# A two-layer graph kernel whose turned edge attributes pass from layer 1 to layer 2 through a scratch table in DRAM

## The chip, the cores and the metric

The kernel runs on one core of a Trainium2 chip. The metric is device time in microseconds (us), from the first to the last instruction of one execution, and what is compared are medians of several executions.

## The reference

Two rounds of message passing over 400,000 edges and 12,500 nodes of 96 features, each edge with 32 attributes. Both rounds read the same attributes.

```python
def _egnn_conv(x, src, dst, edge_attr, W_msg, W_edge, W_root, b):
    msg = x[src] @ W_msg + edge_attr @ W_edge
    agg = jax.ops.segment_max(msg, dst, num_segments=x.shape[0])
    agg = jnp.where(jnp.isneginf(agg), 0.0, agg)
    return agg + x @ W_root + b
...
h = jnp.maximum(_layernorm(x, axis=-1), 0.0)
c1 = leaky_relu(_egnn_conv(h, src, dst, edge_attr, W1_msg, W1_edge, W1_root, b1))
c2 = leaky_relu(_egnn_conv(c1, src, dst, edge_attr, W2_msg, W2_edge, W2_root, b2))
return x + c2
```

Everything is float32. The edges arrive sorted by `dst`.

## The kernel before

Each of the 128 partitions holds 3125 consecutive edges. They are worked through in 125 chunks of T = 25 edges per partition ("columns"), in a ring of RING = 3 buffers. The loop body of every engine is written out for three chunks and runs 41 times in each layer. After layer 1 a pass over the nodes makes the table of messages of layer 2.

For each chunk of an edge pass:

- GpSimd (POOL) gathers ready messages `x[src] @ W_msg`, one indirect DMA of 128 rows for each of 22 columns (22 or 23 in layer 1), from `msg_table` into `rows` (L445).
- The messages of the other columns are computed from `feat_t`, the turned features that lie in SBUF. `pick` (L270 to L288) copies one feature column per edge into `pick_t`. ScalarE (ACT) does 256 such copies per chunk (two columns of 128 edges), VectorE (DVE) 128 in the chunks that gather 22 columns. The address of each copy stands in a register, so before every 8 copies the engine's own instruction stream loads 8 registers from the tile `picks` in SBUF (L276). It asks for two batches of 8 ahead of the one that it copies.
- The attributes `attr` (128 x 800 values, L346) are turned: `turn_attr` on TensorE makes 7 transposes into the PSUM banks `turn_a` and `turn_b` (L579), and ScalarE copies these into `attr_t` (`attr_out`, L772 to L775), one chunk ahead, between the last pick of one chunk and the first of the next.
- TensorE adds up attributes times `w_blocks` (L606), gathered rows (L609) and picked columns times `w_msg` (L616), seven groups of up to four columns (`msg_ready` counts them).
- VectorE keeps the running maximum along the columns in `run` (L1034, one instruction per column). SyncE (SP) stores `run` to `run_rows` (L350), 1200 KB per chunk.
- In layer 1 VectorE and TensorE also count the edges of each node (L1005, L1008, L567).

The order of SyncE's queue is written by hand. For each chunk slot: `ids_loads` (the source ids, then the addresses of the picks, which wait for ScalarE's and VectorE's picks of three chunks before), `attr_loads` (waits for the turns of three chunks before), `edge_store` (waits for VectorE's last column of three chunks before). So all of them are let go around the moment when ScalarE ends its picks of a chunk.

Of the kernel before, what the change touches and what calls it, by code (L numbers as in the profile page):

```python
# [90 lines left out]
def halves(tg, word):  # L91

    return [h for h in range(2) if FROM + 2 * word + h >= tg]
# [20 lines left out]
def build(nc, x, src, dst, edge_attr, w_msg, w_edge, w_root, bias, out):  # L115
    with ExitStack() as ctx:
# [9 lines left out]
        def sems(name, n):  # L126
            return [sem(f"{name}{i}") for i in range(n)]

        pick_table = nc.dram_tensor("pick_table", (P, CHUNKS * 2 * WORDS), I32).ap()  # L130
        msg_table = [nc.dram_tensor(f"msg_table{l}", (N, D), F32).ap() for l in range(2)]
        run_rows = nc.dram_tensor("run_rows", (ROWS, D), F32).ap()
# [109 lines left out]
        class EdgePhase:  # L242

            def __init__(s, name, layer):
                s.tg = POOL_COLUMNS[layer]
                s.by_act, s.by_dve = ([len(halves(tg, w)) for tg in s.tg] for w in (ACT_WORD, DVE_WORD))
                s.attr_loaded, s.ids_loaded = sems(name + "_attr_loaded", RING), sems(name + "_ids_loaded", RING)
                s.picks_loaded = sems(name + "_picks_loaded", RING)
# [61 lines left out]
        def _(sp):  # L310
# [32 lines left out]
            def attr_loads(ph, i, c):  # L343

                wait_slot(sp, ph.turned, 2 * (RING * (i - 1) + c + 1))
                sp.dma_start(attr[:, c, :], attr_chunks[:, RING * i + c, :]).then_inc(ph.attr_loaded[c], 16)  # L346

# [5 lines left out]
            def edge_pass(ph):  # L353
                for c in range(RING):
                    attr_loads(ph, 0, c)
                def step(i, slots):
                    for c in range(slots):
                        ids_loads(ph, i, c)
                        attr_loads(ph, i, c)
                        edge_store(ph, i - 1, c)  # L360

                with sp.Fori(1, FULL) as i:
                    step(i, RING)
                step(FULL, LEFT)
                for c in range(LEFT, RING):
                    edge_store(ph, FULL - 1, c)
                for c in range(LAST):
                    edge_store(ph, FULL, c)

                edge_store(ph, FULL, LAST, 0, TAIL)  # L370
                edge_store(ph, FULL, LAST, TAIL, T)
# [21 lines left out]
            for c in range(RING):  # L393
                ids_loads(edges[1], 0, c)
            edge_pass(edges[1])
            for b in range(NR):
# [99 lines left out]
        def _(pe):  # L496
# [74 lines left out]
            def edge_pass(ph, layer):  # L571
# [12 lines left out]
                def step(i, slots=RING, last=False):  # L584
                    for c in range(slots):
                        k = RING * i + c
                        if not (last and c == LAST):
                            turn_attr(*((i, c + 1) if c + 1 < RING else (i + 1, 0)))
                        if layer == 0 and not (last and c == LAST):
                            histogram(k)  # L590

                        pe.wait_ge(ph.copied, 3 * (k + 1))
                        one_by_one = last and c == LAST
# [26 lines left out]

                turn_attr(0, 0)
                step(0)
# [41 lines left out]
        def _(act):  # L664
# [102 lines left out]
            def edge_pass(ph, turned, setup=None):  # L767
                def attr_out(k, c):

                    wait_slot(act, ph.msg_ready, NQ * (k - RING + 1))  # L770
                    act.wait_ge(ph.turned, 2 * k + 1)
                    act.copy(attr_t[:, c, 0:4 * P], turn_a[:, 0:4 * P]).then_inc(ph.copied, 1)  # L772
# [5 lines left out]
                def step(i, slots=RING, last=False):  # L778
                    for c in range(slots):
# [5 lines left out]
                        if ph.by_act[c]:  # L785
# [4 lines left out]
                            pick(act, act.copy, c, ACT_WORD, halves(ph.tg[c], ACT_WORD)).then_inc(ph.picked_by_act, 1)  # L790
                        if not (last and c == LAST):
                            attr_out(k + 1, (c + 1) % RING)

                act.wait_ge(turned, NT * NG)
                if setup is not None:
                    setup()
                attr_out(0, 0)
                step(0)
# [309 lines left out]
```

## Time and profile before

| | us |
|---|---|
| median of 3 executions | 7679.55 (7671.68 to 7683.21) |
| the profiled execution | 7676.54, span 7674.8 |
| ScalarE busy | 6533.6 (85%) |
| GpSimd busy | 5470.7 (71%) |
| VectorE busy | 4772.7 (62%) |
| TensorE busy | 3937.7 (51%) |

The first chunk of layer 1 starts at about 120 us and the last ends at 3724; layer 2 runs from 3885 to 7524. In the profile, PE is TensorE, and PEld its weight loads. A group's row has the summed busy time, the mean of one instruction in ns, and behind the second bar the idle time of the engine just before those instructions, with what ended it; "issue" there means that the profile shows nothing that the engine waited for. Mean times of overlapped instructions exceed their spacing: ScalarE's picks last 187 ns each and follow each other every 97 ns or less.

### The profile page before, as it was taken

What the parts mean: (1) busy time and instruction counts of PE and PEld (TensorE: products, weight loads), DVE (VectorE), ACT (ScalarE), POOL (GpSimd) and SP (SyncE); (2) the same over time, 40 slices, a digit from 0 to 9 for tenths busy, and PEclk for the clock granted to TensorE, in tenths of its full rate; (3) what the DMA queues carried; (4) which work ended last, traced back from release to release, by engine and by line L of the source; (5) the groups of instructions that cost most, each with busy time, mean ns of one, the idle gap of its engine ahead of it and who ended that gap; (6) DMA issues with size and microseconds to landing.
All of it is one profiled execution on the core that took longest, in us unless ns stands there. A gap on an engine that the chain in (4) does not pass through costs nothing.

```text
span 7674.8 us, 163386 instructions
## 1 busy us (share of the span) xinstructions
PE 3937.7 (51%) x13800; PEld 2628.7 (34%) x13800; DVE 4772.7 (62%) x33848; ACT 6533.6 (85%) x65142; POOL 5470.7 (71%) x5795
## 2 busy tenths in 40 slices
PE   5555555555555555555644445454445454545443
PEld 4333333333333333333532223332323232323233
DVE  6777766667666766677446655555555555555553
ACT  5898988988989888889579888888888888888882
POOL 5777777777777777777477777777677777677765
PEclk9676777777767677676566666666666666666665
DMA  3333333333333333333233333333333333333333
GB/s 114 101 93 101 96 98 100 91 99 100 91 100 93 98 100 95 96 99 92 73 83 101 101 101 93 101 93 99 90 98 97 92 99 90 98 90 99 90 94 89
DMA packets 438444, 734.32 MB, mean 96 GB/s; under 512 B 268129, under 2 KB 281013, under 8 KB 405189
## 3 DMA queue, kind: packets, MB, share of 16 engines
q0 software_dynamic: 183840, 282.75, 17.7%
q1 hardware_dynamic: 243592, 423.22, 17.1%
q10 hardware_dynamic: 9756, 17.95, 0.7%
q14 instruction: 1241, 10.16, 0.5%
q8 instruction: 15, 0.25, 0.0%
HBM read 401.44 MB, written 322.05 MB: 94 GB/s over the span
## 4 chain that ended last, share of the span: by engine, by line
ACT 61%; issue 13%; ACTq 9%; POOL 6%; DVE 6%; PE 3%; DVEq 1%; DMA 1%; POOLq 0%; SPq 0%
ACT pick_t L285 59%; ACTq L276 9%; POOL rows L445 4%; DVE pick_t L285 3%; POOL node_in L477 2%; DVE run L1034 2%; ACT attr_t L772 1%; DVEq L276 1%; PE bank L606 1%; DVE hot L1008 1%; PE bank L609 1%; PE bank L522 1%; ACT attr_t L774 0%; ACT attr_t L775 0%; PE bank L616 0%
## 5 line engine op out<-in xcount | busy, mean ns | idle before, releaser
L285 ACT COPY pick_t<-feat_t 96x1 f32 x64000 | 6212.1, 187 | 698.8 <-issue 650.7
L445 POOL DMA_INDIRECT rows<-msg_table,ids x5541 | 5240.4, 946 | 1956.9 <-issue 1675.5
L606 PE MATMUL bank<-w_blocks,attr_t 128*128 128x384 f32 (+1 forms) x3500 | 1849.4, 619 | 2063.6 <-DVE run L1034 1640.7
L285 DVE COPY pick_t<-feat_t 96x1 f32 x26752 | 1905.5, 141 | 1452.4 <-issue 1444.6
L1034 DVE SCALAR_TENSOR_TENSOR run<-run,pen,bank 128x96 f32<-128x96 f32 x6250 | 1965.4, 314 | 995.2 <-PE bank L616 512.4
L606 PEld LDWEIGHTS bank<-w_blocks,attr_t 128*128 128x128 f32 (+1 forms) x3500 | 822.6, 256 | 2629.1 <-DVE run L1034 1789.4
L609 PE MATMUL bank<-rows,ident 128*128 128x384 f32 (+2 forms) x3000 | 1425.7, 564 | 0.0
L609 PEld LDWEIGHTS bank<-rows,ident 128*128 128x128 f32 x3000 | 741.9, 247 | 615.5 <-issue 392.4
L567 PE MATMUL spare_bank<-hot 128*125 128x100 bf16 x3125 | 363.0, 308 | 984.1 <-DVE hot L1008 984.1
L567 PEld LDWEIGHTS spare_bank<-hot 128*125 128x125 bf16 x3125 | 342.6, 228 | 1028.8 <-DVE hot L1008 1028.8
L616 PE MATMUL bank<-w_msg,pick_t 96*128 96x96 f32 x1418 | 354.0, 352 | 503.1 <-ACT pick_t L285 503.1
L1005 DVE TENSOR_TENSOR hot<-iota_bank,node_p 128x3125 bf16<-128x3125 f32 x125 | 426.3, 3411 | 178.4 <-issue 175.9
L616 PEld LDWEIGHTS bank<-w_msg,pick_t 96*128 96x128 f32 x1418 | 282.4, 243 | 573.3 <-ACT pick_t L285 541.7
L1008 DVE TENSOR_TENSOR hot<-iota_bank,node_j 128x2500 bf16<-128x2500 f32 x125 | 344.0, 2752 | 0.0
L477 POOL DMA_INDIRECT node_in<-run_rows,end_ids x200 | 196.2, 981 | 68.3 <-issue 54.5
L579 PE MATMUL turn_a<-ident,attr 128*128 128x128 f32 x1000 | 205.9, 344 | 2.5 <-ACT attr_t L775 1.4
L772 ACT COPY attr_t<-turn_a 128x512 f32<-128x512 f32 x250 | 143.3, 573 | 43.8 <-PE turn_a L579 43.8
L579 PE MATMUL turn_b<-ident,attr 128*128 128x128 f32 x750 | 169.3, 350 | 0.0
L579 PEld LDWEIGHTS turn_a<-ident,attr 128*128 128x128 f32 x1000 | 164.6, 192 | 3.9 <-issue 2.3
L903 DVE TENSOR_TENSOR node_in<-node_in,bank 125x480 f32<-125x480 f32 x40 | 26.2, 654 | 203.1 <-DMA node_in<-run_rows,end_ids 199.5
L533 PE MATMUL bank<-w_root,feat_t 97*125 97x96 f32 x400 | 100.2, 437 | 79.5 <-DVE node_in L903 79.5
L783 ACT COPY pen<-penalty 128x25 f32 (+1 forms) x250 | 52.2, 209 | 85.4 <-DVE run L1034 82.1
(98 smaller groups left out, 941.9 us busy)
## 6 DMA issues: line engine op xcount, KB each, us to landing
run_rows<-run SPq DMA_DIRECT2D x248, 1200.0 KB
attr<-in_edge_attr SPq DMA_DIRECT2D x250, 400.0 KB, 4.7
rows<-msg_table,ids POOLq DMA_INDIRECT x5541, 2.5
msg_table<-msg_out ACTq DMA_DIRECT2D x40, 234.4 KB
out<-msg_out ACTq DMA_DIRECT2D x20, 234.4 KB
rows<-in_x SPq DMA_DIRECT2D x20, 210.0 KB
msg_out<-in_x SPq DMA_DIRECT2D x20, 210.0 KB
ids<-in_src SPq DMA_DIRECT2D x250, 12.5 KB
```

Source lines behind the costliest of these rows:

```text
L276: engine.load(addresses, picks_by_column[0:1, c, 2 * word + h, at:at + LOADED])
L285: ins = copy(pick_t[:, c, to:to + 1], feat_bytes[:, bass.ds(address - feat_at, 4)].bitcast(F32))
L445: pool.indirect_dma_start(out=rows[:, c, t * D:(t + 1) * D], out_offset=None, in_=table, in_offset=bass.IndirectOffsetOnAxis(ap=ids[:, c, ...
L477: pool.indirect_dma_start(out=node_in[:, b, j * D:(j + 1) * D], out_offset=None, in_=run_rows, in_offset=bass.IndirectOffsetOnAxis(ap=end_ ...
L567: mm = pe.matmul(spare_bank[0:NP, 0:NODES], hot_p[:, t, :], hot_j[:, t, :], start=(t == 0), stop=(t == T - 1))
L579: tr = pe.transpose(into[0:n * DE, (g % 4) * P:(g % 4 + 1) * P], attr[:, c, t * DE:(t + n) * DE], ident[:, :])
L606: pe.matmul(to, attr_t[0:n * DE, c, g * P:(g + 1) * P], w_blocks[layer][0:n * DE, 0:n * D], start=True, stop=False)
L609: mm = pe.matmul(to[:, 0:rest * D], ident[:, :], rows[:, c, t * D:(t + rest) * D], start=False, stop=(t + n <= tg))
L616: mm = pe.matmul(to[:, (u - t) * D:(u - t + 1) * D], pick_t[:, c, (u - FROM) * P:(u - FROM + 1) * P], w_msgs[layer][:, :], start=False, st ...
L1005: dve.tensor_tensor(hot_p, iota_bank[:, 0:NP].unsqueeze(1).to_broadcast([P, T, NP]), node_p[:, bass.ds(T * k, T)].unsqueeze(2).to_broadcas ...
L1008: dve.tensor_tensor(hot_j, iota_bank[:, 0:NODES].unsqueeze(1).to_broadcast([P, T, NODES]), node_j[:, bass.ds(T * k, T)].unsqueeze(2).to_br ...
L1034: dve.scalar_tensor_tensor(out=run[:, c, t * D:(t + 1) * D], in0=was, scalar=pen[:, c, t:t + 1], in1=bank[BANK_OF[g]][:, s * D:(s + 1) * D ...
```

## The change

Layer 1 turns and copies the attributes as before, and SyncE then also stores each chunk of `attr_t` to two scratch tables in DRAM: 128 x 768 values and a tail of 32 x 128 values. Layer 2 loads `attr_t` from them and has no `turn_attr` and no `attr_out`. The load of layer 2 waits for `msg_ready` of three chunks before, where that of layer 1 waits for `turned`. In layer 1 `attr_out` has a further wait, for the store of the slot that it overwrites.

```diff
             def attr_loads(ph, i, c):
 
-                wait_slot(sp, ph.turned, 2 * (RING * (i - 1) + c + 1))
-                sp.dma_start(attr[:, c, :], attr_chunks[:, RING * i + c, :]).then_inc(ph.attr_loaded[c], 16)
+                k = RING * i + c
+                if ph is edges[0]:
+                    wait_slot(sp, ph.turned, 2 * (k - RING + 1))
+                    sp.dma_start(attr[:, c, :], attr_chunks[:, k, :]).then_inc(ph.attr_loaded[c], 16)
+                    return
+                wait_slot(sp, ph.msg_ready, NQ * (k - RING + 1))
+                sp.dma_start(attr_t[:, c, 0:(NQ - 1) * P], turned_table[k, :, :]).then_inc(ph.attr_loaded[c], 16)
+                sp.dma_start(attr_t[0:DE, c, (NQ - 1) * P:NQ * P], turned_tails[k, :, :]).then_inc(ph.attr_loaded[c], 16)
+
+            def attr_saves(ph, i, c):
+
+                if ph is not edges[0]:
+                    return
+                k = RING * i + c
+                sp.wait_ge(ph.copied, 3 * (k + 1))
+                sp.dma_start(turned_table[k, :, :], attr_t[:, c, 0:(NQ - 1) * P]).then_inc(ph.saved[c], 16)
+                sp.dma_start(turned_tails[k, :, :], attr_t[0:DE, c, (NQ - 1) * P:NQ * P]).then_inc(ph.saved[c], 16)
...
                     for c in range(slots):
                         ids_loads(ph, i, c)
                         attr_loads(ph, i, c)
+                        attr_saves(ph, i - 1 + (c + 1) // RING, (c + 1) % RING)
                         edge_store(ph, i - 1, c)
...
-                        if not (last and c == LAST):
+                        if layer == 0 and not (last and c == LAST):
                             turn_attr(*((i, c + 1) if c + 1 < RING else (i + 1, 0)))
...
-                        pe.wait_ge(ph.copied, 3 * (k + 1))
+                        if layer == 0:
+                            pe.wait_ge(ph.copied, 3 * (k + 1))
+                        else:
+                            pe.wait_ge(ph.attr_loaded[c], 32 * (i + 1))
...
                     wait_slot(act, ph.msg_ready, NQ * (k - RING + 1))
+                    wait_slot(act, ph.saved[c], 32 * i)
                     act.wait_ge(ph.turned, 2 * k + 1)
...
-                        if not (last and c == LAST):
-                            attr_out(k + 1, (c + 1) % RING)
+                        if ph is edges[0] and not (last and c == LAST):
+                            attr_out(i + (c + 1) // RING, (c + 1) % RING)
```

Below, SyncE's queue in the loop of layer 1, the slot of one chunk (ISA and REGISTER_ALU rows are waits and sums on registers; `edge0_` stands for layer 1), before:

```order
L331 DMA ids<-in_src 128x25
L88 REGISTER_ALU
L88 REGISTER_ALU [waits edge0_picked_by_act]
L340 ISA [waits edge0_picked_by_dve]
L340 DMA picks<-pick_table 1x512x1
L88 REGISTER_ALU
L346 ISA [waits edge0_turned]
L346 DMA attr<-in_edge_attr 128x800
L349 ISA
L350 ISA [waits edge0_columns]
L350 DMA run_rows<-run 128x2400
```

and of the change:

```order
L343 DMA picks<-pick_table 1x512x1
L88 ISA
L351 ISA [waits edge0_turned]
L351 DMA attr<-in_edge_attr 128x800
L362 ISA
L363 ISA [waits edge0_copied]
L363 DMA turned_table<-attr_t 128x768
L364 ISA
L364 DMA turned_tails<-attr_t 32x128
L367 ISA
L368 ISA [waits edge0_columns]
L368 DMA run_rows<-run 128x2400
```

Two stores of the turned attributes now stand between the load of `attr` and the store of `run`.

ScalarE's queue in the loop of layer 2, from the last picks of one chunk to the first of the next, before:

```order
L285 COPY pick_t<-feat_t 96x1 x16
L88 ISA
L771 ISA [waits edge1_msg_ready]
L772 COPY attr_t<-turn_a 128x512 [waits edge1_turned]
L773 REGISTER_ALU
L774 COPY attr_t<-turn_b 128x256 [waits edge1_turned]
L775 COPY attr_t<-turn_b 32x128
L88 REGISTER_ALU
L783 ISA [waits edge1_columns]
L783 COPY pen<-penalty 128x25
L276 TENSOR_LOAD picks [waits edge1_msg_ready,edge1_picks_loaded1]
```

and of the change:

```order
L288 COPY pick_t<-feat_t 96x1 x16
L88 ISA
L815 ISA [waits edge1_columns]
L815 COPY pen<-penalty 128x25
L88 REGISTER_ALU
L279 TENSOR_LOAD picks [waits edge1_msg_ready,edge1_picks_loaded1]
```

Nine rows between the picks and the register load have become four: the three copies are gone, and with them two waits and sums.

## Rows read from the trace of the kernel before

**Rows 1.** the page: span, and busy time by engine.

```profile
span 7674.8 us, 163386 instructions
...
PE 3937.7 (51%) x13800; PEld 2628.7 (34%) x13800; DVE 4772.7 (62%) x33848; ACT 6533.6 (85%) x65142; POOL 5470.7 (71%) x5795
```

**Rows 2.** stretches: busy (instructions) of PE, PEld, DVE, ACT, POOL; PEclk; DMA share; GB/s.

```profile
300.00:3700.00 3400.00, 1839.08 (x7472) 1243.39 (x7473) 2358.04 (x13416) 3047.22 (x30650) 2480.58 (x2630) 0.71 0.37 96
4000.00:7520.00 3520.00, 1711.74 (x4733) 1061.50 (x4734) 2059.11 (x18554) 3114.70 (x31376) 2510.76 (x2661) 0.67 0.36 95
```

**Rows 3.** the chain of waits, 4700 to 7500, by line.

```profile
by line: ACT pick_t L285 74.6%; ACTq L276 11.6%; issue 10.4%; ACT attr_t L772 1.5%; ACT attr_t L774 0.6%; ACT attr_t L775 0.5%; DVE run L1034 0.2%; PE bank L616 0.2%; ACT pen L783 0.2%; ACTq L799 0.1%; PE bank L606 0.0%; ACTq L788 0.0%; ACT
```

**Rows 4.** groups of layer 2, 4000 to 7520.

```profile
L285 ACT COPY pick_t<-feat_t 96x1 f32 x30896 | 2997.6, 187 | 361.8 <-issue 337.2 <-PE bank L609 13.0 <-PE bank L616 1.2
L445 POOL DMA_INDIRECT rows<-msg_table,ids x2661 | 2510.8, 944 | 959.8 <-issue 795.6 <-PE bank L616 164.2
...
L616 PE MATMUL bank<-w_msg,pick_t 96*128 96x96 f32 x726 | 192.8, 361 | 245.1 <-ACT pick_t L285 245.1
...
L772 ACT COPY attr_t<-turn_a 128x512 f32<-128x512 f32 x120 | 68.8, 573 | 0.0
```

**Rows 5.** timeline, end of one layer-2 chunk, ScalarE and SyncE.

```profile
5032.72 0.57 ACT L772 COPY attr_t<-turn_a 128x512 f32<-128x512 f32 x1
...
5033.62 0.21 ACT L783 COPY pen<-penalty 128x25 f32 x1
...
5034.10 0.74 SPq L346 DMA_DIRECT2D attr<-in_edge_attr  x1
...
5035.62 0.36 SPq L350 DMA_DIRECT2D run_rows<-run  x1
...
5039.05 0.84 ACT L285 COPY pick_t<-feat_t 96x1 f32 x8 [1.41 <-issue]
...
5040.75 1.42 ACT L285 COPY pick_t<-feat_t 96x1 f32 x14 [0.85 <-issue]
```

**Rows 6.** register loads, a quiet stretch of layer 2, 5012 to 5030.

```profile
L276 ACTq TENSOR_LOAD <-picks x24: 536/542/548, 5011.8 to 5029.9; - x24
```

**Rows 7.** register loads over that chunk's end, 5030.5 to 5032.7.

```profile
L276 ACTq TENSOR_LOAD <-picks x2: 543/546/549, 5030.7 to 5032.3; - x2
```

**Rows 8.** register loads under that chunk's store, 5036.9 to 5041.

```profile
L276 ACTq TENSOR_LOAD <-picks x3: 547/1477/2032, 5037.0 to 5040.9; - x3
```

**Rows 9.** groups, layer 1, 300 to 3700: ScalarE's picks.

```profile
L285 ACT COPY pick_t<-feat_t 96x1 f32 x30178 | 2931.9, 187 | 312.8 <-issue 291.7
```

**Rows 10.** timeline, one layer-1 chunk, SyncE and ScalarE.

```profile
2142.11 0.58 SPq L346 DMA_DIRECT2D attr<-in_edge_attr  x1
...
2144.65 0.36 SPq L350 DMA_DIRECT2D run_rows<-run  x1
...
2147.51 0.84 ACT L285 COPY pick_t<-feat_t 96x1 f32 x8 [1.11 <-issue]
```

**Rows 11.** register loads, layer 1, before that store (2142 to 2144.7).

```profile
L276 ACTq TENSOR_LOAD <-picks x3: 542/543/576, 2142.5 to 2144.0; - x3
```

**Rows 12.** register loads, layer 1, under that store (2144.7 to 2149.2).

```profile
L276 ACTq TENSOR_LOAD <-picks x4: 542/932/1731, 2144.8 to 2149.1; - x4
```

**Rows 13.** busy time by microsecond; the columns are those of rows 2.

```profile
2143.00:2144.00 1.00, 0.51 (x5) 0.23 (x3) 0.90 (x4) 1.00 (x11) 0.44 (x1) 1.00 0.78 79
2144.00:2145.00 1.00, 0.00 (x0) 0.00 (x0) 0.96 (x4) 1.00 (x12) 0.69 (x2) 1.00 0.95 262
...
2147.00:2148.00 1.00, 0.00 (x0) 0.00 (x0) 1.00 (x2) 0.49 (x6) 0.71 (x1) 0.88 1.17 442
5013.00:5014.00 1.00, 0.00 (x0) 0.00 (x0) 0.57 (x8) 1.00 (x12) 0.69 (x2) 1.00 0.14 30
```

**Rows 14.** DMA issues: KB each, us to landing.

```profile
run_rows<-run SPq DMA_DIRECT2D x248, 1200.0 KB
attr<-in_edge_attr SPq DMA_DIRECT2D x250, 400.0 KB, 4.7
```

More of the change, by code:

```diff
@@ L130, in build @@
         pick_table = nc.dram_tensor("pick_table", (P, CHUNKS * 2 * WORDS), I32).ap()
+        turned_table = nc.dram_tensor("turned_table", (CHUNKS, P, (NQ - 1) * P), F32).ap()
+        turned_tails = nc.dram_tensor("turned_tails", (CHUNKS, DE, P), F32).ap()
         msg_table = [nc.dram_tensor(f"msg_table{l}", (N, D), F32).ap() for l in range(2)]
@@ L246, in __init__ @@
                 s.by_act, s.by_dve = ([len(halves(tg, w)) for tg in s.tg] for w in (ACT_WORD, DVE_WORD))
+                s.saved = sems(name + "_saved", RING)
                 s.attr_loaded, s.ids_loaded = sems(name + "_attr_loaded", RING), sems(name + "_ids_loaded", RING)
@@ L355, in edge_pass @@
                     attr_loads(ph, 0, c)
+                attr_saves(ph, 0, 0)
                 def step(i, slots):
@@ L365, in edge_pass @@
                 for c in range(LEFT, RING):
+                    attr_saves(ph, FULL - 1 + (c + 1) // RING, (c + 1) % RING)
                     edge_store(ph, FULL - 1, c)
                 for c in range(LAST):
+                    attr_saves(ph, FULL, c + 1)
                     edge_store(ph, FULL, c)
@@ L394, in _ @@
                 ids_loads(edges[1], 0, c)
+            sp.wait_ge(edges[0].msg_ready, NQ * CHUNKS)
+            for c in range(RING):
+                sp.wait_ge(edges[0].saved[c], 32 * (FULL + (c < LEFT)))
             edge_pass(edges[1])
@@ L619, in step @@
                             mm.then_inc(ph.msg_ready, 1)
-                turn_attr(0, 0)
+                if layer == 0:
+                    turn_attr(0, 0)
                 step(0)
@@ L767, in edge_pass, with attr_out @@
             def edge_pass(ph, turned, setup=None):
-                def attr_out(k, c):
+                def attr_out(i, c):
+                    k = RING * i + c
                     wait_slot(act, ph.msg_ready, NQ * (k - RING + 1))
+                    wait_slot(act, ph.saved[c], 32 * i)
                     act.wait_ge(ph.turned, 2 * k + 1)
@@ L796, in edge_pass @@
                     setup()
-                attr_out(0, 0)
+                if ph is edges[0]:
+                    attr_out(0, 0)
                 step(0)
```

## The prediction, made before the changed kernel ran

> **What bounds the kernel now.** I first read the page for the engines' shares [rows 1], then the two edge layers by themselves, as they are 94% of the span [rows 2]. A chunk is 256 picks on ScalarE, so the groups give the period of a chunk: in layer 2 30896 / 256 = 120.7 chunks in 3520 us, 29.2 us each [rows 4]; in layer 1 30178 / 256 = 117.9 chunks in 3400 us, 28.8 us each [rows 9].
>
> ScalarE sets that period. The chain of waits of layer 2 is its picks (74.6%), its register loads L276 (11.6%) and "issue" (10.4%) [rows 3]. TensorE waits for ScalarE's picks, 245 us before L616, and GpSimd waits 164 us for a buffer (L616 again) [rows 4]. GpSimd's own work is 2510.8 + 795.6 = 3306 us, 27.4 us a chunk: it is second, 1.8 us behind. VectorE is busy 2059 of 3520 us in layer 2 and 2358 of 3400 in layer 1 [rows 2].
>
> Within ScalarE the reader should look one level deeper, because it decides what a removed copy is worth. Each batch of 8 picks needs a register load of 543 ns in the instruction stream. In a quiet stretch 24 loads start between 5011.8 and 5029.9, one every 18.1 / 23 = 0.787 us [rows 6], and 8 picks take 8 x 97 = 0.776 us of the datapath (2997.6 / 30896 = 97 ns each [rows 4]). So the stream and the datapath run at nearly the same pace and the stream is a hair slower. At the end of a chunk the first register load for the next chunk starts at 5032.3 [rows 7], while the copy of the turned attributes starts only at 5032.72 [rows 5]: the stream has gone past the copies before they execute. They fill datapath time under which the stream loads its next registers.
>
> The idle time of ScalarE is 361.8 us in layer 2 [rows 4], 3.0 us a chunk, and 312.8 us in layer 1 [rows 9], 2.65 us a chunk. It sits where SyncE's transfers run. After the store of `run` is issued at 5035.62, ScalarE idles 1.41 and 0.85 us [rows 5], its register loads take up to 2032 ns and three of them start within 3.9 us, one every 1.95 us [rows 8]. In layer 1 the loads under a store take up to 1731 ns, four starts in 4.3 us, one every 1.43 us [rows 12]. Before that store, while the load of `attr` was moving (issued at 2142.11 [rows 10]; DMA share 0.78 in the microsecond from 2143 [rows 13]), they took 542 to 576 ns [rows 11]. So what slows them is a store out of SBUF, or one that is queued behind a load.
>
> **The change, part by part.**
>
> *Layer 1, the added stores.* 400 KB per chunk, as much as `attr` has, beside 1200 KB of `run` [rows 14]. The busiest microsecond of a store moves 442 GB/s with the gathers in it [rows 13]; with about 400 for the store, 409,600 bytes take 1.0 us, and I allow 1.2 for packets a third as long. Under a store ScalarE's stream loses 1 - 0.787 / 1.43 = 45% (layer 1) to 1 - 0.787 / 1.95 = 60% (layer 2) of its pace: 0.45 to 0.72 us a chunk. I take 0.55.
>
> *Layer 1, their place.* They are issued right behind the load of `attr`, so its tail now has a store queued behind it. Layer 2 shows that already: there the store follows the load's issue by 1.5 us [rows 5], in the shown chunk of layer 1 by 2.5 us [rows 10], and the idle time is 3.0 against 2.65 us. I take the difference, 0.35 us; the bounds are 0 and 0.7 (1.2 us at 60%). The store of `run` itself is issued at most 0.7 us later, and the ids behind it too; both are needed two chunks on, so I cost this at nothing. If that cover were gone, VectorE would wait for its buffer, up to 2 us a chunk.
>
> *Layer 1, the added wait* in front of the copies is one more instruction of the stream. By the next paragraph such a one takes about 0.06 us; I take 0.1 with its register sum, bounds 0 and 0.15. The semaphore itself was met two chunks before.
>
> Sum for layer 1: 0.55 + 0.35 + 0.1 = 1.0 us a chunk, bounds 0.45 and 1.55; over 124 chunks +124 us (+56 to +192). GpSimd there needs (2480.58 busy [rows 2] plus 0.3 us a gather) / 117.9 = 27.7 us, so ScalarE stays the bound and nothing absorbs the delay.
>
> *Layer 2, the copies.* Two ends. If the datapath counted, the saving would be the 0.90 us from the start of L772 to that of L783 [rows 5]. If the stream counts, only its own time for the removed instructions goes. From its last load of a chunk to the first of the next pass 5032.3 - 5030.7 = 1.6 us [rows 7]; 0.54 are the load and 2 x 0.24 the handing out of 16 picks (0.787 - 0.543 for 8), which leaves 0.57 us for nine instructions, of which five go: 0.32 us. Since every chunk meets a store in which the datapath runs dry (the 1.41 and 0.85 us [rows 5]), any lead of the datapath is lost there and the stream decides. I take 0.4 us, near that end; over 124 chunks -50 us (-30 to -112), and -2 us at the layer's start, where the first turn and copies go.
>
> *Layer 2, transfers.* 400 KB are loaded as before, in two pieces. The load now waits for TensorE's last group instead of the turns and is issued 1 us later, just ahead of the store of `run`. A load alone is harmless [rows 11], so this may move ScalarE's idle time by 0.2 us either way; I take 0. It lands two chunks before it is used.
>
> *Layer 2, TensorE* loses seven transposes a chunk. It waits for ScalarE at L616 [rows 4], so they are worth nothing.
>
> Sum: 7676.5 (the profiled execution) + 124 - 52 = 7749. The median of the executions lies 3 us above the profiled one, which gives 7752; I say 7750. Less than 0.2%, 15 us, is about what a measurement of this kernel cannot tell from no change.
>
> **The rivals.**
>
> *The transfers are hidden and the copies count in full (faster).* Then layer 1 costs only the wait, +12 us, and layer 2 gives 0.90 x 124 + 2 = 114 us: 7578. For it: DMA is busy only 37% of the time [rows 2]. Against it: the 1731 and 2032 ns loads [rows 8, 12]. The Trainium skill has this rule (SBUF — State Buffer, "SBUF: two separate sides"): engine ports and DMA ports are disjoint, so a DMA cannot slow a compute operation. By that rule the forecast would be this rival's 7578. A register load is no compute operation, and the rows put its slowing beside the stores. Chance 0.05.
>
> *The stores cost their mean and the copies most of theirs (faster).* Layer 1's idle time grows in step with the bytes, 2.65 x 400 / 1600 = 0.66 at most, 0.45 at the low bound, with no earlier start: +56 to +75 us; layer 2 gives 0.75 to 0.9: -95 to -114. That is 7640 to 7660. It decides from the point where the datapath keeps its lead through the store. Chance 0.09.
>
> *They cancel.* Layer 1 +0.6 and layer 2 -0.55 us a chunk: 7665 to 7695. Chance 0.12.
>
> *VectorE becomes the bound of layer 1 (much slower).* Its own register loads also run under the stores, and it has 1042 us of idle time over 117.9 chunks there, 8.8 us each [rows 2]; part of it is its own loads. It would need over 4 us more per chunk before it sets the pace; then 7850 and up. Chance 0.05.
>
> **How the numbers follow.** The forecast, slower by 0.2% to 1.7% (7695 to 7810), has 0.69, the last rival 0.05, cancelling 0.12, the two faster ones 0.14. The range from 7675 to 7805 leaves out the faster rivals and the far end above; the likeliest case's own range is 7705 to 7800. Slower 0.74, same 0.12, faster 0.14.
>
> **What would show it.** Right: in layer 1 ScalarE's idle time before the picks rises from 2.65 to about 3.6 us a chunk and the period to 29.8; in layer 2 the copies are gone, the idle time rises by about half a microsecond, because the loads that they covered are bare, and the period falls only to 28.8. Wrong: an idle time in layer 1 that stays (the stores are free), a layer-2 period near 28.3 (the copies counted in full), or TensorE and GpSimd rows that no longer wait for ScalarE in layer 1.

## The result and the profile after

| | before | after |
|---|---|---|
| median (us) | 7680.27 (7671.68 to 7683.21, 4 runs) | 7746.64 (7738.03 to 7754.59, 4 runs) |
| ratio | | 1.0085, 95% interval 1.0071 to 1.01 |
| the profiled execution | 7676.54, span 7674.8 | 7738.03, span 7736.3 |

The changed kernel is slower by 66 us. The forecast was 7750, with a range of 7675 to 7805.

The page of the changed kernel, span and busy time by engine; its counterpart is [rows 1]:

```profile
span 7736.3 us, 162150 instructions
...
PE 3877.0 (50%) x12925; PEld 2533.1 (33%) x12925; DVE 4772.7 (62%) x33848; ACT 6448.6 (83%) x64767; POOL 5468.2 (71%) x5795
```

ScalarE has 85 us less work and the kernel takes 62 us longer. Where the time went is read from the first and the last pick of each layer. The rows are ScalarE's picks within a layer: count, ns (min/median/max), start of the first to start of the last. First the kernel before, then the changed one:

```profile
L285 ACT COPY pick_t<-feat_t x32000: 185/186/195, 123.6 to 3723.7; 96x1 f32 x199
L285 ACT COPY pick_t<-feat_t x32000: 185/186/194, 3887.4 to 7523.5; 96x1 f32 x199
```

```profile
L288 ACT COPY pick_t<-feat_t x32000: 185/186/194, 123.6 to 3869.3; 96x1 f32 x199
L288 ACT COPY pick_t<-feat_t x32000: 185/187/193, 4029.8 to 7586.1; 96x1 f32 x199
```

| stretch | before | after | difference | forecast |
|---|---|---|---|---|
| layer 1 | 3600.1 | 3745.7 | +145.6 | +124 |
| between the layers | 163.7 | 160.5 | -3.2 | -2 |
| layer 2 | 3636.1 | 3556.3 | -79.8 | -50 |
| behind layer 2, to the end of the span | 151.3 | 150.2 | -1.1 | 0 |
| sum | | | +61.5 | +72 |

Each layer moved in the forecast direction, and by more than forecast: layer 1 by 1.17 us a chunk, layer 2 by -0.64. The two errors, 22 and 30 us, have opposite signs, so the total is nearer than its terms: that part of the hit is luck.

The stretches inside the layers (busy time and instructions of PE, PEld, DVE, ACT, POOL, then PEclk, DMA share and GB/s), as [rows 2]:

```profile
300.00:3800.00 3500.00, 1853.81 (x7383) 1248.71 (x7384) 2329.04 (x13239) 3014.81 (x30273) 2470.04 (x2619) 0.69 0.38 107
4100.00:7600.00 3500.00, 1636.82 (x3958) 962.75 (x3958) 2088.12 (x18826) 3067.61 (x31433) 2545.70 (x2699) 0.67 0.35 98
```

ScalarE's share falls from 90% to 86% in layer 1, where it has the same work per chunk, and it stays the busiest. The groups say what the engine waited for. Layer 1, 300 to 3800 (columns as in [rows 4, 9]):

```profile
L288 ACT COPY pick_t<-feat_t 96x1 f32 x29809 | 2901.6, 187 | 440.7 <-issue 423.6
L470 POOL DMA_INDIRECT rows<-msg_table,ids x2619 | 2471.1, 944 | 1030.3 <-issue 777.0 <-PE bank L644 253.3
...
L644 PE MATMUL bank<-w_msg,pick_t 96*128 96x96 f32 x620 | 158.0, 359 | 347.8 <-ACT pick_t L288 347.5
```

29809 / 256 = 116.4 chunks in 3500 us, 30.06 us each, against 28.8 [rows 9]. The idle time in front of the picks is 440.7 / 116.4 = 3.79 us a chunk, against 2.65: +1.13 of the +1.2 us stands there, and it is "issue", so no engine was waited for. TensorE waits for ScalarE's picks (347.5 us before L644), and GpSimd waits for L644 (253.3 us). ScalarE is still the bound, and it is its own instruction stream that is late.

Layer 2, 4100 to 7600:

```profile
L288 ACT COPY pick_t<-feat_t 96x1 f32 x31311 | 3050.0, 187 | 353.2 <-issue 308.2 <-PE bank L644 18.5 <-PE bank L637 5.1
L470 POOL DMA_INDIRECT rows<-msg_table,ids x2695 | 2542.7, 943 | 892.0 <-issue 816.0 <-PE bank L644 75.7 <-PE bank L637 0.3
```

31311 / 256 = 122.3 chunks, 28.6 us each, against 29.2 [rows 4]. The idle time per chunk is 353.2 / 122.3 = 2.89 us; before it was 3.0. It did not rise by the half microsecond of the forecast. The chain of waits from 4700 to 7500 has nearly the shares of [rows 3], without the copies:

```profile
by line: ACT pick_t L288 74.8%; ACTq L279 11.4%; issue 10.4%; DVE run L1067 1.3%; DVE pick_t L288 0.9%; PE bank L644 0.5%; DVEq L279 0.3%; ACT pen L815 0.2%; ACTq L832 0.1%; ACTq L820 0.0%; DVEq L88 0.0%; ACTq L815 0.0%; ACTq L269 0.0%; DVE
```

The added stores and their loads among the DMA issues (KB each, us to landing), beside those of [rows 14]:

```profile
attr<-in_edge_attr SPq DMA_DIRECT2D x125, 400.0 KB, 4.6
turned_table<-attr_t SPq DMA_DIRECT2D x125, 384.0 KB, 4.0
attr_t<-turned_table SPq DMA_DIRECT2D x125, 384.0 KB
```

One chunk of layer 1 of the changed kernel, in the timeline of SyncE and ScalarE (start, duration, count, and in square brackets the idle time ahead), which answers to [rows 10]:

```profile
2130.85 0.57 ACT L804 COPY attr_t<-turn_a 128x512 f32<-128x512 f32 x1
...
2132.48 0.58 SPq L351 DMA_DIRECT2D attr<-in_edge_attr  x1
2133.35 0.37 SPq L363 DMA_DIRECT2D turned_table<-attr_t  x1
2133.90 1.09 SPq L364 DMA_DIRECT2D turned_tails<-attr_t  x1
2135.26 0.35 SPq L368 DMA_DIRECT2D run_rows<-run  x1
2135.80 0.35 SPq L334 DMA_DIRECT2D ids<-in_src  x1
2135.90 0.84 ACT L288 COPY pick_t<-feat_t 96x1 f32 x8 [0.79 <-issue]
2137.77 0.84 ACT L288 COPY pick_t<-feat_t 96x1 f32 x8 [1.03 <-issue]
2139.49 5.63 ACT L288 COPY pick_t<-feat_t 96x1 f32 x58 [0.89 <-issue]
```

and its register loads, up to and behind the store of `run` (count, ns min/median/max, first and last start):

```profile
L279 ACTq TENSOR_LOAD <-picks x6: 544/548/1406, 2130.5 to 2134.5; - x6
L279 ACTq TENSOR_LOAD <-picks x4: 547/1456/1652, 2134.5 to 2139.7; - x4
```

Before the change no load ahead of that store took over 576 ns [rows 11]. Now the one that starts at 2134.5 (it stands in both rows) takes 1406 ns: it starts 0.8 us before the store of `run` is issued and 1.2 us behind the issue of the store of `turned_table`.

The end of a chunk of layer 2 of the changed kernel, which answers to [rows 5]:

```profile
5076.74 0.21 ACT L815 COPY pen<-penalty 128x25 f32 x1
...
5077.28 4.17 ACT L288 COPY pick_t<-feat_t 96x1 f32 x40 [0.34 <-issue]
5078.58 0.49 SPq L354 DMA_DIRECT2D attr_t<-turned_table  x1
5079.30 0.34 SPq L355 DMA_DIRECT2D attr_t<-turned_tails  x1
5080.02 0.38 SPq L368 DMA_DIRECT2D run_rows<-run  x1
...
5082.08 0.84 ACT L288 COPY pick_t<-feat_t 96x1 f32 x8 [0.62 <-issue]
5084.24 0.84 ACT L288 COPY pick_t<-feat_t 96x1 f32 x8 [1.32 <-issue]
```

The idle time of 0.34 us behind `pen` is new: the copies that lay there before covered a register load. The other two, 0.62 and 1.32 us, are less than the 1.41 and 0.85 of before together.

From the trace I worked out two more quantities for every kernel below, as means over 120 chunks of a layer. The **excess** is the sum of what the 32 register loads that ScalarE makes for a chunk take over 543 ns. The **time of the store** is the median time from the end of ScalarE's last pick of a chunk to the issue of the store of `run`. Their values before and after:

| | excess, layer 1 | excess, layer 2 | time of the store, 1 / 2 |
|---|---|---|---|
| before | 2.26 | 2.57 | 3.73 / 2.65 |
| after | 3.37 | 2.21 | 4.15 / 3.43 |
| difference | +1.12 | -0.36 | |

From the start of the last register load of a chunk to the end of its picks it is 2.17 us in both kernels and both layers. So a chunk ends a fixed time behind its last register load, and what moves the period is what moves that stream: the excess, and the gap between the last load of one chunk and the first of the next. That gap, as a mean over the chunks of layer 2, is 2.55 us before and 2.35 after.

### The profile page after: what moved, and what is told of

It reads as the page before. It is cut to its first block, busy times and chain, and to the rows that moved or that the text cites. A ratio compares the mean times of both kernels' runs of the same rounds, so it can differ in the third digit from the quotient of the medians.

```text
span 7736.3 us, 162150 instructions
## 1 busy us (share of the span) xinstructions
PE 3877.0 (50%) x12925; PEld 2533.1 (33%) x12925; DVE 4772.7 (62%) x33848; ACT 6448.6 (83%) x64767; POOL 5468.2 (71%) x5795
## 4 chain that ended last, share of the span: by engine, by line
ACT 61%; issue 13%; ACTq 10%; POOL 6%; DVE 6%; PE 3%; DMA 1%; DVEq 1%; POOLq 0%; SPq 0%
ACT pick_t L288 60%; ACTq L279 9%; POOL rows L470 4%; DVE pick_t L288 2%; DVE run L1067 2%; POOL node_in L502 2%; DVEq L279 1%; PE bank L644 1%; PE bank L634 1%; DVE hot L1041 1%; PE bank L547 1%; DMA node_in<-run_rows,end_ids 1%; ACT attr_t L804 1%; PE bank L637 0%; ACT pen L815 0%
## 5 line engine op out<-in xcount | busy, mean ns | idle before, releaser
L634 PE MATMUL bank<-w_blocks,attr_t 128*128 128x384 f32 (+1 forms) x3500 | 1885.5, 630 | 2105.9 <-DVE run L1067 1612.2
L634 PEld LDWEIGHTS bank<-w_blocks,attr_t 128*128 128x128 f32 (+1 forms) x3500 | 839.8, 262 | 2685.5 <-DVE run L1067 1764.8
L637 PE MATMUL bank<-rows,ident 128*128 128x384 f32 (+2 forms) x3000 | 1464.3, 577 | 0.0
L644 PE MATMUL bank<-w_msg,pick_t 96*128 96x96 f32 x1418 | 372.1, 362 | 586.6 <-ACT pick_t L288 586.3
L644 PEld LDWEIGHTS bank<-w_msg,pick_t 96*128 96x128 f32 x1418 | 290.9, 248 | 663.4 <-ACT pick_t L288 630.3
L558 PEld LDWEIGHTS bank<-w_root,feat_t 97*125 97x125 f32 x400 | 95.3, 326 | 83.1 <-DVE node_in L936 83.0
L804 ACT COPY attr_t<-turn_a 128x512 f32<-128x512 f32 x125 | 71.7, 573 | 42.6 <-PE turn_a L604 42.6
L547 PE MATMUL bank<-w_msg,feat_t 96*125 96x96 f32 x400 | 98.8, 433 | 1.4 <-ACT feat_t L737 1.4
L604 PE MATMUL turn_a<-ident,attr 128*128 128x128 f32 x500 | 98.1, 331 | 1.1 <-ACT attr_t L807 0.7
```

Of the source, the lines that this page charges most:

```text
L558: mm = pe.matmul(to[0:NP, j * D:(j + 1) * D], feat_by_tile[:, GT * q + j, :], w_roots[layer][:, :], start=True, stop=True)
L634: pe.matmul(to, attr_t[0:n * DE, c, g * P:(g + 1) * P], w_blocks[layer][0:n * DE, 0:n * D], start=True, stop=False)
L637: mm = pe.matmul(to[:, 0:rest * D], ident[:, :], rows[:, c, t * D:(t + rest) * D], start=False, stop=(t + n <= tg))
L644: mm = pe.matmul(to[:, (u - t) * D:(u - t + 1) * D], pick_t[:, c, (u - FROM) * P:(u - FROM + 1) * P], w_msgs[layer][:, :], start=False, st ...
```

## The experiments

The kernel before was measured again beside every group of experiments, and ratios and differences go by that: 7668.76 us beside *saves_only*, *loads_only*, *late_loads* and *copy_twice*, 7682.65 beside *extra_loads*, *dram_copies*, *saves_behind* and *loads_of_16*, 7672.04 beside *store_first*, *one_piece* and *two_pieces*, 7678.22 beside *two_pieces_both*.

**Each half of the change by itself.** *saves_only* has the stores, the waits on them and layer 2 as before.

```diff
-                wait_slot(sp, ph.msg_ready, NQ * (k - RING + 1))
-                sp.dma_start(attr_t[:, c, 0:(NQ - 1) * P], turned_table[k, :, :]).then_inc(ph.attr_loaded[c], 16)
-                sp.dma_start(attr_t[0:DE, c, (NQ - 1) * P:NQ * P], turned_tails[k, :, :]).then_inc(ph.attr_loaded[c], 16)
+                wait_slot(sp, ph.turned, 2 * (k - RING + 1))
+                sp.dma_start(attr[:, c, :], attr_chunks[:, k, :]).then_inc(ph.attr_loaded[c], 16)
...
```

> Layer 1 as in the change (turned attributes are also stored), layer 2 as before (it turns and copies them). Theory: the added stores slow ScalarE's register loads, 1.2 us a chunk of layer 1 in the trace of the change, so 7680 + 1.2 x 124 = about 7829, with layer 2 at 29.2 us a chunk. Rival, that layer 1 costs only what the whole change lost (66 us) and layer 2 gives nothing: 7746.

Measured: 7825.06 us (7819.66 to 7830.85), ratio 1.0201 (1.0184 to 1.0218). The stores cost 156 us. The excess in layer 1 is 3.43 us, in layer 2 it stays at 2.6.

*loads_only* has layer 2 of the change and no stores. Its loads read the input attributes, which nothing has turned, so layer 2 computes with other values.

```diff
-                sp.dma_start(attr_t[:, c, 0:(NQ - 1) * P], turned_table[k, :, :]).then_inc(ph.attr_loaded[c], 16)
-                sp.dma_start(attr_t[0:DE, c, (NQ - 1) * P:NQ * P], turned_tails[k, :, :]).then_inc(ph.attr_loaded[c], 16)
+                sp.dma_start(attr_t[:, c, 0:(NQ - 1) * P], attr_chunks[:, k, 0:(NQ - 1) * P]).then_inc(ph.attr_loaded[c], 16)
+                sp.dma_start(attr_t[0:DE, c, (NQ - 1) * P:NQ * P], attr_chunks[0:DE, k, 0:P]).then_inc(ph.attr_loaded[c], 16)
...
             def attr_saves(ph, i, c):
 
-                if ph is not edges[0]:
-                    return
+                return
...
```

> Layer 2 as in the change, but with no stores in layer 1; its loads take pieces of the same size and shape out of the input attributes, which are not turned, so layer 2 computes with other values. Theory: layer 2 falls by 0.66 us a chunk as in the trace of the change, layer 1 stays: 7680 - 82 - 2 = about 7596. If the removed copies counted in full, 0.90 us a chunk: about 7566. If only the stream's time of the copies counted, 0.2 us: about 7655.

Measured: 7602.66 us, ratio 0.9911 (0.9895 to 0.9928), a period of 28.62 us in layer 2. The two halves, +156 and -66 us, add up to +90, against the 66 of the change. Each half is uncertain by some 13 us and the change by some 11, so it is not shown that more than noise lies between the sum and the change.

**Are the copies worth their datapath time?** *copy_twice* repeats the longest copy in every chunk of both layers.

```diff
                     act.wait_ge(ph.turned, 2 * k + 1)
+                    act.copy(unused[:, c, 0:4 * P], turn_a[:, 0:4 * P])
                     act.copy(attr_t[:, c, 0:4 * P], turn_a[:, 0:4 * P]).then_inc(ph.copied, 1)
```

> The kernel before with ScalarE's largest copy of the turned attributes (128 x 512, 0.57 us, 0.48 us apart from the next) made a second time, into a tile that nobody reads, in all 250 chunks. Theory, that ScalarE's instruction stream decides: one more instruction of about 0.06 us, 7680 + 15 = about 7695. Rival, that the datapath decides: 0.48 x 250 = 120 us more, about 7800.

The timeline at one chunk's end:

```profile
5051.91 0.57 ACT L773 COPY unused<-turn_a 128x512 f32<-128x512 f32 x1
...
5052.39 0.58 ACT L774 COPY attr_t<-turn_a 128x512 f32<-128x512 f32 x1
```

The added copy takes 0.48 us of the datapath from start to start, 120 us over 250 chunks. Measured: 7700.94 us, ratio 1.0045 (1.0028 to 1.0062), which is 32 us or 0.13 us each (uncertain by 0.05). That is twice what the theory gave and about a quarter of the rival: most of a copy there is covered.

**What of the stores slows the register loads?** *extra_loads* puts loads of as many bytes in the stores' place, *dram_copies* writes the same tables from DRAM. Layer 2 is that of before in both.

```diff
-                sp.dma_start(turned_table[k, :, :], attr_t[:, c, 0:(NQ - 1) * P]).then_inc(ph.saved[c], 16)
+                sp.dma_start(unused[:, c, 0:(NQ - 1) * P], attr_chunks[:, k, 0:(NQ - 1) * P]).then_inc(ph.saved[c], 16)
```

```diff
-                sp.dma_start(turned_table[k, :, :], attr_t[:, c, 0:(NQ - 1) * P]).then_inc(ph.saved[c], 16)
+                sp.dma_start(turned_table[k, :, :], attr_chunks[:, k, 0:(NQ - 1) * P]).then_inc(ph.saved[c], 16)
```

(The second, small store of a chunk is replaced in the same way.)

> As the kernel with the added stores alone, but in their place SyncE loads as many bytes, in the same two pieces, from the input attributes into a tile that nobody reads. Theory, that reads of SBUF by a store slow ScalarE's register loads and writes of SBUF by a load do not: the added load only pushes the store of the run back, at most 0.3 us a chunk with the wait, 7680 to 7720. Rival, that every transfer slows them: as much as the stores, about 7829.

> As the kernel with the added stores alone, but in their place SyncE copies as many bytes, in the same two pieces, from the input attributes to the scratch tables, DRAM to DRAM, with no SBUF in it. Theory, that reads of SBUF matter: at most 0.3 us a chunk, 7680 to 7720. Rival, that the busy DMA engines are what matters: about 7829.

Measured: 7678.72 us, ratio 0.9991 (0.9982 to 1.0001), and 7673.21 us, ratio 0.9988 (0.9978 to 0.9997). ScalarE's picks in layer 1, 300 to 3700, in *saves_only*, *extra_loads* and *dram_copies*:

```profile
L288 ACT COPY pick_t<-feat_t 96x1 f32 x28928 | 2815.7, 187 | 433.6 <-issue 416.9
```

```profile
L289 ACT COPY pick_t<-feat_t 96x1 f32 x30182 | 2932.3, 187 | 306.9 <-issue 288.7
```

```profile
L288 ACT COPY pick_t<-feat_t 96x1 f32 x30277 | 2938.7, 187 | 303.2 <-issue 284.4
```

**Is it the place of the stores?** *saves_behind* is the change with the stores behind the store of `run`.

```diff
                         attr_loads(ph, i, c)
-                        attr_saves(ph, i - 1 + (c + 1) // RING, (c + 1) % RING)
                         edge_store(ph, i - 1, c)
+                        attr_saves(ph, i - 1 + (c + 1) // RING, (c + 1) % RING)
```

> The change with the two added stores behind the store of the run instead of ahead of it. Same bytes. Theory: the time of the slowed register loads goes with the bytes out of SBUF (1.0 us at 400 GB/s, half of it lost), and the rest of the 1.2 us comes from the place right behind the load of the attributes, 0.35 us a chunk: 7746 - 43 = about 7703. Rival, that only the bytes count: 7746.

Measured: 7743.51 us, ratio 1.0069 (1.0053 to 1.0086), and 30.02 us a chunk in layer 1 against 30.05. The two orders cost the same. That does not show that a place is worth nothing: with the added stores behind it, the store of `run` is issued 2.80 us behind the last pick of layer 1 instead of 4.15, and by the relation below an earlier store of `run` is dearer by up to 0.5 us. If it was so here, the added stores themselves were dearer by as much where they stood right behind the load; no run takes the two apart.

**Why did layer 2 gain more than the copies?** The first idea was that the load of layer 2 starts later. *late_loads* does that alone, in both layers.

```diff
-                wait_slot(sp, ph.turned, 2 * (RING * (i - 1) + c + 1))
+                wait_slot(sp, ph.msg_ready, NQ * (RING * (i - 1) + c + 1))
```

> The kernel before with one wait changed: the load of the attributes waits for TensorE's last group of three chunks before (as in layer 2 of the change) instead of for the turns, in both layers. Theory, that the later issue of the load is what shortened the slowed register loads of layer 2 (2.57 to 2.21 us a chunk): 0.36 us a chunk in layer 2 and up to that in layer 1, 7680 - 45 to 7680 - 80, about 7620. Rival, that the missing transposes or copies did it: 7680.

Measured: 7662.23 us, ratio 0.9995 (0.9985 to 1.0004); the excess in layer 2 is 2.54, as before. That idea fell. In layer 1 the same run brings the store of `run` from 2.35 to 1.05 us behind the load of `attr`, and the excess does not rise (2.18 against 2.26).

*one_piece* is *loads_only* with one DMA for the load instead of two; it too computes layer 2 with other values. The diff is against *loads_only*.

```diff
-                sp.dma_start(attr_t[:, c, 0:(NQ - 1) * P], attr_chunks[:, k, 0:(NQ - 1) * P]).then_inc(ph.attr_loaded[c], 16)
-                sp.dma_start(attr_t[0:DE, c, (NQ - 1) * P:NQ * P], attr_chunks[0:DE, k, 0:P]).then_inc(ph.attr_loaded[c], 16)
+                sp.dma_start(attr_t[:, c, 0:T * DE], attr_chunks[:, k, :]).then_inc(ph.attr_loaded[c], 16)
...
```

> As the run with the loads alone (layer 2 without turns and copies, no stores in layer 1, attributes not turned), but layer 2 loads its 400 KB in one piece, so that SyncE issues one DMA less ahead of the store. Asks what shortened the slowed register loads of layer 2 from 2.57 to 2.2 us a chunk. If it was the second piece, which lets the store start later: back to 2.55 us and 7603 + 45 = about 7648. If it was the missing copies and transposes: 7603.

Measured: 7645.27 us, ratio 0.9967 (0.9955 to 0.9979). Of the gain of *loads_only*, 66 us, 27 are left: 0.2 us a chunk (28.98 against 29.18), which is what the copies were worth. The excess is 2.61 again. In the timeline the store of `run` follows the load at once:

```profile
5052.51 0.34 SPq L354 DMA_DIRECT2D attr_t<-in_edge_attr  x1
5053.11 0.36 SPq L366 DMA_DIRECT2D run_rows<-run  x1
```

*two_pieces* is the kernel before, with the load of layer 2 late and in two pieces, and *two_pieces_both* does it in both layers. The diff is that of *two_pieces_both*; in *two_pieces* the new lines stand behind a test for layer 2.

```diff
-                wait_slot(sp, ph.turned, 2 * (RING * (i - 1) + c + 1))
-                sp.dma_start(attr[:, c, :], attr_chunks[:, RING * i + c, :]).then_inc(ph.attr_loaded[c], 16)
+                wait_slot(sp, ph.msg_ready, NQ * (RING * (i - 1) + c + 1))
+                sp.dma_start(attr[:, c, 0:(NQ - 1) * P], attr_chunks[:, RING * i + c, 0:(NQ - 1) * P]).then_inc(ph.attr_loaded[c], 16)
+                sp.dma_start(attr[:, c, (NQ - 1) * P:T * DE], attr_chunks[:, RING * i + c, (NQ - 1) * P:T * DE]).then_inc(ph.attr_loaded[c], 16)
...
```

> The kernel before, but in layer 2 the load of the attributes waits as in the change and is issued in two pieces (768 and 32 values of each partition). The counterpart of the run with one piece: if the second piece is what shortened the slowed register loads, 7680 - 45 = about 7635; if the missing copies and transposes did it, 7680.

> The kernel before, with the load of attr waiting for msg_ready (that of three chunks before) and cut into two pieces (768 and 32 values of each partition) in both layers. Layer 2 is as in two_pieces, whose ratio was 0.9947. Theory: the excess of ScalarE's register loads over 0.543 us depends on how far behind the load of attr the store of run is issued. In layer 1 the store is issued 3.7 us after ScalarE's last pick already (2.65 us in layer 2), and the excess is 2.54, 2.08 and 2.15 us in the three slots; a second piece should bring only the first slot down to about 2.1, so at most 0.45 x 41 = 18 us: 7680 x 0.9947 - 18 = 7621 us, between 7615 and 7640, ratio 0.992 to 0.995. Rival: a second piece is worth 0.35 us per chunk in layer 1 as in layer 2, wherever the store was: another 43 us, 7596 us, ratio 0.989. Second rival: the late load in layer 1 is in the way of the store (the store follows it more closely), and layer 1 loses: above 7650.

Measured: 7628.86 us, ratio 0.9947 (0.9932 to 0.9962), and 7611.27 us (7604.55 to 7612.51), ratio 0.991 (0.9897 to 0.9924). The second is the best of all kernels here: it beats the kernel before by 0.9% and the changed one by 1.7%, with every transpose and copy still in it. In *two_pieces* the second piece takes SyncE until the store of `run` is late:

```profile
5034.31 0.35 SPq L350 DMA_DIRECT2D attr<-in_edge_attr  x1
5034.85 1.26 SPq L351 DMA_DIRECT2D attr<-in_edge_attr  x1
5036.39 0.36 SPq L355 DMA_DIRECT2D run_rows<-run  x1
```

| | excess, layer 1 | excess, layer 2 | time of the store, 1 / 2 |
|---|---|---|---|
| late_loads | 2.18 | 2.54 | 3.63 / 2.65 |
| one_piece | 2.23 | 2.61 | 3.68 / 2.55 |
| loads_only | 2.24 | 2.26 | 3.66 / 3.29 |
| two_pieces | 2.27 | 2.17 | 3.66 / 3.45 |
| two_pieces_both | 2.11 | 2.21 | 4.11 / 3.46 |

In the layers that an edit leaves alone the excess is 2.23 to 2.27 in layer 1 and 2.57 to 2.69 in layer 2, so a difference of 0.1 says nothing.

The gain of layer 2 comes back with the second piece: without it the late wait and the missing copies leave the excess at 2.5 to 2.6 us, with it the excess is 2.2 us with or without copies. What goes along with it in each of these rows is a later store of `run`, and the same relation holds between the chunks of one kernel. In layer 1 of the kernel before, the 26 chunks whose store comes 2.4 to 2.8 us behind the last pick have a mean excess of 2.60 us, the 27 from 3.6 to 4.0 have 2.15 and the 37 from 4.0 to 4.6 have 2.07. The first slot of the ring had its store at 2.80 and an excess of 2.54; in *two_pieces_both* it has 3.98 and 2.04. The distance from the load to the store is not what counts: in layer 2 it is 1.35 us for the stores of before at 2.4 to 2.8 us (excess 2.76) and 1.24 for those of *two_pieces_both* at 3.2 to 3.6 us (2.17).

**The store ahead of the load.** *store_first* is the kernel before with those two calls swapped on SyncE.

```diff
-                        attr_loads(ph, i, c)
                         edge_store(ph, i - 1, c)
+                        attr_loads(ph, i, c)
```

> The kernel before with SyncE's store of the run ahead of its load of the attributes in each slot. Same bytes, same waits. Theory, that a store is dear also while it is queued behind a load (layer 1 loses 2.1 us a chunk to slowed register loads where the store follows the load by 2.6 us, 2.5 us where it follows by 1.5): with nothing ahead of the store only its own time counts, 0.2 us a chunk less in layer 1 and 0.5 in layer 2, 7680 - 87 = about 7593. Rival, that the bytes out of SBUF alone set the loss: 7680.

Measured: 7845.12 us, ratio 1.0233 (1.0219 to 1.0247): the theory missed by 250 us and in sign. The excess rises to 3.07 and 3.15 us. The chunk's timeline shows the load issued 0.6 us behind the store and 1.8 us of idle time; the row below it has the register loads of that stretch:

```profile
5073.72 0.37 SPq L350 DMA_DIRECT2D run_rows<-run  x1
5074.35 1.74 SPq L346 DMA_DIRECT2D attr<-in_edge_attr  x1
...
5077.02 0.84 ACT L285 COPY pick_t<-feat_t 96x1 f32 x8 [1.80 <-issue]
```

```profile
L276 ACTq TENSOR_LOAD <-picks x4: 556/1014/2422, 5073.8 to 5078.5; - x4
```

It is tempting to blame the load behind the store. The packets in the trace speak against that for most of it: in this chunk those of `run` move from 5074.58, the register load of 2.42 us lasts from 5074.56 to 5076.98, and the first packet of `attr` moves only at 5078.20. As a mean of a layer, 1.9 of the 3.0 to 3.1 us of excess had passed before the first packet of `attr`. What the swap did at once is to let `run` move sooner. Its issue is 2.7 us behind the last pick in both layers (before 3.73 in layer 1, 2.65 in layer 2), and nothing is queued ahead of it:

| | first packet of `run` behind the last pick (median), layer 1 / 2 | excess, layer 1 / 2 |
|---|---|---|
| store_first | 3.66 / 3.55 | 3.07 / 3.15 |
| before | 4.87 / 4.45 | 2.26 / 2.57 |
| late_loads | 5.10 / 4.70 | 2.18 / 2.54 |
| two_pieces_both | 5.25 / 4.96 | 2.11 / 2.21 |

So *store_first* lies where the relation between the chunks would put it: the sooner the store moves, the larger the excess. Whether the load behind it adds a part of its own is not shown.

**Fewer register loads.** *loads_of_16* loads 16 registers at a time and asks for one batch ahead instead of two, on ScalarE and VectorE.

```diff
-LOADED = 8
+LOADED = 16
...
-            ready = [loaded(*batches[0]), loaded(*batches[1])]
+            ready = [loaded(*batches[0])]
...
```

> The kernel before with 16 registers per register load in place of 8, asked for one batch ahead in place of two, on ScalarE and VectorE. Theory, that ScalarE's stream decides: half as many register loads; if a load of 16 takes 0.8 us, 16 x 0.8 + 256 x 0.03 = 20.5 us of stream a chunk against 25.2, so the datapath (24.8 us) and then GpSimd (27.4 and 27.7 us) become the bound: 7680 - 250 x 1.2 = about 7380, and half as many slowed loads. Rival, that a load's time is per register (1.09 us for 16): no gain, 7680, or a loss from having one batch less ahead, up to 7750.

Measured: 8009.88 us, ratio 1.0414 (1.0397 to 1.0432). Both sides missed. Its register loads in a quiet stretch, and two at a chunk's end, the second of them under a store:

```profile
L276 ACTq TENSOR_LOAD <-picks x11: 1015/1021/1027, 5010.5 to 5026.5; - x11
...
L276 ACTq TENSOR_LOAD <-picks x2: 1019/2346/3673, 5032.7 to 5034.2; - x2
```

A load of 16 registers takes 1.02 us, nearly twice the 0.543 for 8, and 3.67 us under the store. The price goes nearly by the register, so there was little to save. From the start of a chunk's last register load to its last pick it is 4.12 us here instead of 2.17. Probably a longer load with one batch ahead instead of two is covered less; that was not separated.

## Why the prediction came out as it did

- **The bound** was read rightly. The period is set by ScalarE's stream of register loads; 2.17 us from the last of them to the last pick in every kernel that loads 8 at a time.
- **Layer 1, the added stores** (0.55 us) and **their place** (0.35). The sum was too small: together they gave 0.9 us, and the excess rose by 1.12. The term of the bytes was mis-sized. I had priced the transfer at 400 GB/s for 1.2 us, and in the trace of the change the packets of `turned_table` are under way for 2.0 us a chunk (median of layer 1). The reason for the term of the place does not hold: it came from the store of `run` following the load more closely in layer 2, and *late_loads* makes it follow more closely in layer 1 at no cost. How the 1.12 us divide between bytes and place stays open, as *saves_behind* moves the store of `run` too. The excess per byte of `run`, 2.26 x 400 / 1200 = 0.75 us, would have been nearer, and is still too small.
- **Layer 1, the added wait** (0.1 us). It moved the first register load of a chunk by 0.07 us (a median gap of 1.75 us against 1.68 from the last load of the chunk before).
- **Layer 2, the copies** (-0.4 us): right in kind, too large in size. *one_piece* gives 0.2, and *copy_twice* 0.13 us for one copy more, where the datapath counts 0.48. The gap in the stream between two chunks fell by 0.2 us in the change, where I had priced the removed instructions at 0.32.
- **Layer 2, transfers** (0, at most 0.2 either way): this step failed. The smaller excess gave back 0.36 us a chunk, 45 of the 80 us. I had seen the second piece but looked only at when the load starts. *two_pieces* has the gain with all copies in place, and *late_loads* has none of it with the later wait alone, so it needs the second DMA; with it the store of `run` is issued 0.8 us later (3.43 against 2.65). That this delay is what counts fits all rows, but no run delays the store alone.
- **The idle time of layer 2** was to rise by half a microsecond and fell by 0.1. The bare register loads are there (0.34 us behind `pen` in the chunk shown), but the hold of the store is shorter by as much.
- **GpSimd and VectorE** stayed behind ScalarE in layer 1: GpSimd waits 253.3 us for L644, and L644 347.5 us for the picks.

Of the rivals, the one with hidden transfers (7578) fell in both halves: the stores cost 156 us and the copies gave 27. The rule that it went by (the Trainium skill, SBUF — State Buffer, "SBUF: two separate sides") agrees with *extra_loads* and *dram_copies*, which are free, and with the picks, which take 187 ns in every kernel. The register loads, which are no compute operation, do slow down: they take up to 2.03 us under a store out of SBUF [rows 8], instead of 0.54. The rival of mean costs gave the copies 0.75 to 0.9 us a chunk, and all of layer 2 gave 0.64. The rival in which they cancel had a gain in layer 2 of 0.55 us, near the measured 0.64, but the stores cost twice its 0.6.

What stays open is why a later store of `run` goes with a smaller excess. The runs show that it does, between kernels and between chunks, but not what it meets when it is early, nor that its time is the cause. It is also open whether the two DMA pieces have an effect besides the delay.

## What to carry to other kernels

Where an engine lives on register loads from SBUF, look at the duration of these loads around each transfer before pricing any transfer as hidden: in this kernel stores out of SBUF had a price there, loads and copies within DRAM next to none. Work of the datapath that lies under such loads was worth here a fifth to a third of its datapath time. An edit that trades engine work for DMA traffic also shifts the rest of the DMA queue; cost the transfers behind it at their new times, since here what came with that shift was worth more than the removed copies and could be had without the change.

## What the hardware did that was not expected

- A store that reads SBUF holds ScalarE's register loads (0.54 us each, up to 3.67 us for one of 16 registers), and 400 KB more of it raised their excess by 1.1 us per chunk; the same bytes loaded, or moved within DRAM, cost nothing in sum (7678.72 and 7673.21 us, against 7682.65).
- The sooner the store moves behind the last pick, the more it holds them: an excess of 3.1 us with its first packet 3.6 us behind, of 2.1 to 2.2 with 5.0 to 5.3 us. That the time is the cause is not shown.
- A register load costs by its registers: 0.543 us for 8, 1.02 us for 16.
